# Inverse roots of channel norms: spread over the partitions by DMA instead of TensorE, in a fused audio kernel

### What is the reference?

```python
def _cnorm(x, g, b):
    m = jnp.mean(x, axis=1, keepdims=True)
    v = jnp.var(x, axis=1, keepdims=True, ddof=1)
    return (x - m) * jax.lax.rsqrt(v + EPS) * g[None, :, None] + b[None, :, None]

h = jax.nn.relu(_cnorm(_conv(x, conv0_w, conv0_b, 5, 3), n0_w, n0_b))
h = jax.nn.relu(_cnorm(_conv(h, conv1_w, conv1_b, 4, 2), n1_w, n1_b))
h = jax.nn.relu(_cnorm(_conv(h, conv2_w, conv2_b, 2, 1), n2_w, n2_b))
h = jax.nn.relu(_cnorm(_conv(h, conv3_w, conv3_b, 2, 1), n3_w, n3_b))
...
```

### What was edited?

The three bf16 parts, the selecting matrices and the 112 spreads are gone. The sync engine's queue stores the rows of roots in DRAM, two transfers a step, and then reads each row 128 times, as one transfer that fills a 128 x 512 fp32 tile in SBUF, into a ring of three such tiles. VectorE normalises from there. The two banks that the spreads had go to the outputs of convolutions 1 to 3, which now take turns over four banks and wait until the fourth tile back is moved out, where it was the second; convolution 0 keeps its two. The sync engine's other transfers, the rows of the first layer's statistics, are now issued step by step between the reads.

```diff
 
 VROWS = 32
 NRING = 3
+NWIDE = 3
 LOOP_FROM, LOOP_TO = 3, 15
...
 CONV_FIRST = (("wc23", [P, 2, 8, P], F32R), ("W0", [P, P], F32R), ("selV", [P, 2, VROWS], F32),
-              ("selB", [P, NTILE, P], BF16), ("RS", [P, T1], BF16), ("vs", [P, T1], F32), ("iv", [P, T1], F32),
-              ("rs", [P, T1], F32), ("rr", [P, T1], F32), ("mt", [P, T1], BF16))
+              ("vs", [P, T1], F32), ("iv", [P, T1], F32), ("rs", [P, T1], F32), ("RB", [P, NWIDE, T1], F32))
...
         sp.dma_start(TG[BW:BW + 1, :, :], bias_row).then_inc(tg_in, 16)
 
         sp.dma_start(wraw[:, :, :], a["wconv"]).then_inc(w_in, 16)
-        for group in range(NSETS):
-            if group:
-                load_x(group)
-            for k in range(NTAP):
-                m = group * NTAP + k
-                sp.wait_ge(low_ready, m + 1)
-                rows = scratch[k:2 * NTAP:NTAP, group * SET * T0:(group + 1) * SET * T0]
-                sp.dma_start(rows.rearrange("i (p t) -> p i t", p=P), row_slot(m).bitcast(F32)).then_inc(row_out(m), 16)
-
-        rows_stored(sp, NSETS - 1)
-        for dst, name in ((raw1, "mlp1"), (raw2, "mlp2")):
-            sp.dma_start(dst, a[name]).then_inc(mlp_in, 16)
+
+        def store(m):
+            group, k = divmod(m, NTAP)
+            sp.wait_ge(low_ready, m + 1)
+            rows = scratch[k:2 * NTAP:NTAP, group * SET * T0:(group + 1) * SET * T0]
+            sp.dma_start(rows.rearrange("i (p t) -> p i t", p=P), row_slot(m).bitcast(F32)).then_inc(row_out(m), 16)
+
+        def roots_stored(g):
+            sp.wait_ge(rs_done, g)
+            for turn in range(2):
+                sp.dma_start(roots_of[turn * GS:(turn + 1) * GS, :], rs[turn:P:VROWS, :]).then_inc(roots_out, 16)
+
+        def wide(g, n, tile):
+            at = norms_before(g) + n
+            group, turn = lane_of(tile)
+            if n == 0:
+                sp.wait_ge(roots_out, 32 * g)
+            until(sp, n_done, at - NWIDE + 1)
+            src = bass.AP(roots_of.tensor, roots_of.offset + (turn * GS + group) * T1, [(0, P), (1, T1)])
+            sp.dma_start(RB[:, at % NWIDE, :], src).then_inc(wide_in[at % NWIDE], 16)
+
+        for m in range(NTAP):
+            store(m)
+        load_x(1)
+
+        def step(g, par):
+            norms = list(enumerate(norm_tiles(g)))
+
+            def rows(place):
+                for m in rows_at(g, place):
+                    store(m)
+
+            def wides(first, end):
+                for n, tile in norms[first:end]:
+                    wide(g, n, tile)
+
+            if g == NSETS * SET_GROUPS - SET_GROUPS:
+                rows_stored(sp, NSETS - 1)
+                for dst, name in ((raw1, "mlp1"), (raw2, "mlp2")):
+                    sp.dma_start(dst, a[name]).then_inc(mlp_in, 16)
+            rows(0)
+            rows(1)
+            if g % SET_GROUPS == SET_GROUPS - 1 and set_at(g) + 1 < NSETS:
+                load_x(set_at(g) + 1)
+            if has(g, "batch"):
+                roots_stored(g)
+            wides(0, 3)
+            rows(2)
+            wides(3, 5)
+            rows(3)
+            wides(5, 7)
+            rows(4)
+
+        each_iteration(sp, step)
...
@@ -661,7 +703,7 @@
                 pull(ahead_steps, 3)
             if has(g, "batch"):
                 act.wait_ge(iv_done, g * 4)
-                until(act, parts_done, g * 4 - 6)
+                until(act, n_done, norms_before(g))
                 nc.scalar.activation(rs[:, :], iv[:, :], ACT.Sqrt).then_inc(rs_done, 1)
             if conv1:
                 for r in range(4):
@@ -803,10 +834,10 @@
         def normalise(g, par, n, tile):
             at = norms_before(g) + n
             slot = n % NRING
-            dve.wait_ge(spread, at + 1)
+            dve.wait_ge(wide_in[at % NWIDE], 16 * (at // NWIDE + 1))
 
             until(dve, relu_done, norms_before(g) + max(n - NRING + 1, 0))
-            nc.vector.tensor_tensor(N[:, slot, :], RB[norms_par(g, par, n)][:, :], sums_of(1 - par, tile), ALU.mult)\
+            nc.vector.tensor_tensor(N[:, slot, :], RB[:, at % NWIDE, :], sums_of(1 - par, tile), ALU.mult)\
                 .then_inc(n_done, 1)
 
         def split(g, par, n, tile):
@@ -874,24 +905,9 @@
                 low0(g * 4 + 3, 1, 0)
             if g >= NG:
                 pull(ahead_steps, 3)
-            if batch:
-                dve.wait_ge(rs_done, g)
-                nc.vector.tensor_copy(mt[:, :], rs[:, :]).then_inc(parts_done, 1)
-                dve.wait_ge(parts_done, g * 4 - 3)
-                nc.vector.scalar_tensor_tensor(rr[:, :], mt[:, :], minus[:, 0:1], rs[:, :], ALU.mult, ALU.add)\
-                    .then_inc(parts_done, 1)
             if conv1:
-                low0(g * 4 + 3, 1, 1)
-            if batch:
-                dve.wait_ge(parts_done, g * 4 - 2)
-                nc.vector.tensor_copy(mt[:, :], rr[:, :]).then_inc(parts_done, 1)
-                dve.wait_ge(parts_done, g * 4 - 1)
-                until(dve, spread, norms_before(g))
-                nc.vector.scalar_tensor_tensor(RS[:, :], mt[:, :], minus[:, 1:2], rr[:, :], ALU.mult, ALU.add)\
-                    .then_inc(parts_done, 1)
-            if conv1:
-                low0(g * 4 + 3, 1, 2)
-                low0(g * 4 + 3, 1, 3)
+                for r in range(1, 4):
+                    low0(g * 4 + 3, 1, r)
             if step_at(g, 2):
                 quadratic(step_at(g, 2))
             for m in rows_at(g, 3):
@@ -1047,29 +1063,13 @@
                 begun.add(group)
             mm.then_inc(var_done, 1)
 
-        def bcast(g, par, n, tile):
-
-            if n == 0:
-                pe.wait_ge(parts_done, g * 4)
-
-            until(pe, n_done, norms_before(g) + (n - 1))
-            nc.tensor.matmul(RB[norms_par(g, par, n)][:, :], selB[:, row_of(tile), :], RS[:, :], start=True, stop=True).then_inc(spread, 1)
-
         pe.wait_ge(psetup, 1)
         for r in range(4):
             conv0(0, r, 0)
...
@@ -1081,13 +1081,11 @@
                 if step_at(g, s):
                     f.update({9: lambda: turn(step_at(g, s)), 21: lambda: quad(step_at(g, s))})
                 if s == 3:
-                    return {**f, **dict.fromkeys((1, 6, 12, 18), spread_next)}
+                    return f
                 f = {**f, **{1 + 5 * r: lambda r=r: conv0(g * 4 + (s + 1), r, (s + 1) % RSLOTS) for r in range(4)}}
-                if s == 2:
-                    f[20] = spread_next
                 return f
 
-            in_conv3 = {2: spread_next, 4: lambda: patch(0), 9: lambda: patch(1), 10: spread_next}
+            in_conv3 = {4: lambda: patch(0), 9: lambda: patch(1)}
             in_conv2 = {3: lambda: patch(2), 8: lambda: patch(3)}
             if conv1_on:
                 conv1(g, 0, fills(0))
@@ -1954,12 +1946,12 @@
 
 def conv_bank_of(g, n):
 
-    return 2 + (convs_before(g) + n) % 2
+    return (2, 3, 5, 6)[(convs_before(g) + n) % 4]
 
 
 def left_before(g, n):
 
-    return max(convs_before(g) + n - 1, 0)
+    return max(convs_before(g) + n - 3, 0)
 
 
 SET_GROUPS = SET // GS
```

More of the change, by code:

```diff
@@ L134, in tiles_of @@
     return tiles(g) if isinstance(g, int) else full
-BASE = (("F", [P, B * T3], F32), ("cols", [P, NCOLS], F32), ("ident", [P, P], F32), ("minus", [P, 2], F32),
+BASE = (("F", [P, B * T3], F32), ("cols", [P, NCOLS], F32), ("ident", [P, P], F32),
         ("bc", [P, 3], F32))
@@ L152 @@
             ("onesC", [P, P], F32), ("w0", [RROWS, 2, P], F32), ("w0k", [RROWS, 4], F32), ("w0m", [RROWS, 2], F32),
-            ("w0t", [RROWS, 2, P], F32), ("w0p", [RROWS, P], F32R), ("part0", [RROWS, 3], F32),
-            ("rows_of", [P, NTILE], F32))
+            ("w0t", [RROWS, 2, P], F32), ("w0p", [RROWS, P], F32R), ("part0", [RROWS, 3], F32))
 TAPS = (("wraw", [P, 16, P], F32), ("wmean", [P, 16], F32))
@@ L339, in __init__ @@
         self.rs_done = sem("rs_done")
-        self.parts_done = sem("parts_done")
-        self.spread = sem("spread")
+        self.roots_out = sem("roots_out")
+        self.wide_in = [sem(f"wide_in{i}") for i in range(NWIDE)]
         self.n_done = sem("n_done")
@@ L395, in convolutions @@
 def convolutions(nc, a, sb, s, bank):
-    F, cols, ident, minus, bc, W1, wc1, R, wc23 = sb["F"], sb["cols"], sb["ident"], sb["minus"], sb["bc"], sb["W1"], sb["wc1"], sb["R"], sb["wc23"]
-    W0, selV, selB, RS, vs, iv, rs, rr, mt, A0 = sb["W0"], sb["selV"], sb["selB"], sb["RS"], sb["vs"], sb["iv"], sb["rs"], sb["rr"], sb["mt"], sb["A0"]
+    F, cols, ident, bc, W1, wc1, R, wc23 = sb["F"], sb["cols"], sb["ident"], sb["bc"], sb["W1"], sb["wc1"], sb["R"], sb["wc23"]
+    W0, selV, RB, vs, iv, rs, A0 = sb["W0"], sb["selV"], sb["RB"], sb["vs"], sb["iv"], sb["rs"], sb["A0"]
     Y1, sq1, A1, A2, N, AF, Y23, sq23, xs, XT0 = sb["Y1"], sb["sq1"], sb["A1"], sb["A2"], sb["N"], sb["AF"], sb["Y23"], sb["sq23"], sb["xs"], sb["XT0"]
@@ L401, in convolutions @@
```

(20 more changed lines are left out.)

### What does the profiler show before the change?

The page is one execution under the profiler, slowest core; times in us unless marked ns, Lnnn a source line. Parts: engine busy times, 40 slices in busy tenths (PEclk is TensorE's granted clock), DMA queues, the critical chain, the costliest instruction groups (busy, mean ns, idle before and its releaser), DMA issues.

```text
span 1134.9 us, 16264 instructions
## 1 busy us (share of the span) xinstructions
PE 1053.2 (93%) x5178; PEld 790.2 (70%) x5178; DVE 772.3 (68%) x1724; ACT 621.4 (55%) x1163; POOL 306.5 (27%) x764
## 2 busy tenths in 40 slices
PE   4298899999999999989999998999999999889998
PEld 3176666777766777767777775657777777678886
DVE  5756686686886687777668668764533647499983
ACT  2235555665665565675566566555344434467665
POOL 1511223121233211323222111000400503177841
PEclk9599999999999999999999999999999999999998
DMA  2511123101113101114111100002000000123222
GB/s 65 154 29 29 29 75 103 25 20 39 39 57 108 29 21 29 48 51 128 30 29 29 30 20 1 1 1 99 1 1 1 1 1 2 29 63 81 77 73 60
DMA packets 46787, 48.44 MB, mean 43 GB/s; under 512 B 14859, under 2 KB 43566, under 8 KB 44206
## 3 DMA queue, kind: packets, MB, share of 16 engines
q1 hardware_dynamic: 41058, 29.97, 8.8%
q0 software_dynamic: 5120, 17.31, 6.1%
q10 hardware_dynamic: 524, 0.12, 0.1%
HBM read 25.15 MB, written 13.63 MB: 34 GB/s over the span
## 4 chain that ended last, share of the span: by engine, by line
PE 74%; DVE 11%; ACT 6%; issue 4%; POOL 3%; DMA 1%; SPq 1%; ACTq 0%; DVEq 0%; POOLq 0%
PE bank L995 26%; PE bank L1420 18%; PE bank L1020 11%; PE bank L977 5%; PE bank L1045 3%; DVE A L799 2%; PE bank L1056 2%; PE bank L1872 2%; PE bank L962 2%; ACT A L595 1%; PE bank L1433 1%; DVE st L1656 1%; ACT sq L608 1%; POOL S L496 1%; DVE rr L881 1%
## 5 line engine op out<-in xcount | busy, mean ns | idle before, releaser
L995 PE MATMUL bank<-A,wc 128*128 128x512 f32 x1536 | 429.2, 411 | 0.0
L995 PEld LDWEIGHTS bank<-A,wc 128*128 128x128 f32 x1536 | 291.0, 191 | 70.4 <-ACT sq L608 6.7
L799 DVE SCALAR_TENSOR_TENSOR A<-bank,A 128x512 fp32r<-128x512 f32 x256 | 171.2, 682 | 128.9 <-ACT A L595 128.3
L595 ACT ACTIVATE A<-bank 128x512 fp32r<-128x512 f32 x256 | 149.0, 599 | 120.0 <-PE bank L977 116.1
L1420 PE MATMUL bank<-A,R 128*128 128x512 f32 x768 | 185.8, 395 | 3.1 <-ACT Y L1334 2.6
L1420 PEld LDWEIGHTS bank<-A,R 128*128 128x128 f32 x768 | 143.7, 188 | 40.3 <-ACT Y L1334 4.7
L1020 PE MATMUL bank<-A,wc 128*128 128x512 f32 x576 | 154.3, 407 | 3.6 <-DVE A L830 2.5
L977 PE MATMUL bank<-R,W 128*128 128x512 f32 x256 | 108.0, 425 | 42.4 <-DMA R<-scratch 24.2
L606 ACT ACTIVATE Y<-bank,bc 128x512 f32<-128x512 f32 x112 | 76.7, 685 | 118.6 <-PE bank L995 85.1
L1020 PEld LDWEIGHTS bank<-A,wc 128*128 128x128 f32 x576 | 108.6, 189 | 28.6 <-DVE A L830 3.4
L508 POOL DMA_DIRECT2D R<-scratch x64 | 34.2, 534 | 282.4 <-PE bank L977 278.0
(11 more groups left out here) (160 smaller groups left out, 1381.1 us busy)
## 6 DMA issues: line engine op xcount, KB each, us to landing
scratch<-S SPq DMA_DIRECT2D x44, 256.0 KB, 2.2
R<-scratch POOLq DMA_DIRECT2D x64, 176.0 KB, 3.3
GW<-wx SPq DMA_DIRECT2D x64, 129.0 KB, 2.2
R<-scratch POOLq DMA_DIRECT2D x64, 88.0 KB, 3.7
xs<-in_xpad SPq DMA_DIRECT2D x4, 642.5 KB, 5.7
wx<-in_wr SPq DMA_DIRECT2D x1, 2064.0 KB
out<-O SPq DMA_DIRECT2D x16, 128.0 KB, 2.0
wraw<-in_wconv SPq DMA_DIRECT2D x1, 1024.0 KB, 5.0
```

Source lines behind the costliest of these rows:

```text
L595: nc.scalar.activation(A0[:, slot, 0, r, 1:T1 + 1], P0[r % 2][:, :], ACT.Relu).then_inc(h0_high, 1)
L799: nc.vector.scalar_tensor_tensor(A0[:, slot, 1, r, 1:T1 + 1], P0[r % 2][:, :], 0.0, A0[:, slot, 0, r, 1:T1 + 1].bitcast(F32), ALU.max, ALU ...
L995: mm = nc.tensor.matmul(conv_bank(g, s)[:, :], wc1[:, w, tap, :], A0[:, s % 2, x, r, o:o + T1], start=(n == 0), stop=(n == 23))
```

### How fast was the old version?

| | before |
|---|---|
| median of 3 runs | 1139.81 us (1137.7 to 1141.76) |
| the profiled execution's own time | 1136.72 us |
| its span | 1134.9 us |
| PE (TensorE) busy | 1053.2 us, 93% |
| DVE (VectorE) busy | 772.3 us, 68% |
| ACT (ScalarE) busy | 621.4 us, 55% |
| POOL (GpSimd) busy | 306.5 us, 27% |
| mean granted TensorE clock | 0.976 of full speed |
| DMA | 48.44 MB, mean 43 GB/s |

### What happened to the run time?

Slower: a run takes 0.87% more time than it did.

The changed kernel took 1148.86 us (median of 4, 1146.49 to 1153.47) against 1138.76 us before: a ratio of 1.0087, 95% interval 1.0055 to 1.012. It is slower by about 10 us; 20 us less had been forecast.

What follows compares the result with a forecast made beforehand. TensorE was taken to set the pace in the steady state. Removing 112 spreads saves 25 us, less 5 us of waits for splits, so 20 us less: 1120 us, range 1106 to 1144.

Steps and rivals of the forecast that it cites:

- A spread is worth 0.23 us, 25 us in all: TensorE's stream: 1.37 us between spreads less five matmuls of 0.227 leaves 0.23 per spread, 25 us for 112.
- The four banks bring 0 to 2 us: Convolution outputs: four bank waits become looser, but TensorE hardly waits for them, so a gain of 0 to 2 us.
- That is about even: Root to first normalisation: store plus 256 KB read, 4.4 us and two issues, against 5.2 us before.
- I take off 0.3 us in each of 16 groups, 5 us: Second conv2: TensorE, arriving over 1 us earlier, waits for some last splits; 0.3 us per group, 5 us lost.
- The rival of the prediction: Reads over 2 us apart: TensorE waits 2 us per group, 32 against 25 saved, 1147 us; slower given 0.14.

### Why was the prediction wrong?

The main cause: the change trades some 24 us of TensorE's stream for a store and a read in a row, and these stand in a ring of waits (a chain that leads from one step's instructions back to the same ones of the next step) that was already as long as the stream. With the reads issued ahead of the roots and the row stores (the stores of the first layer's statistics, which the change puts between the reads in three steps) put last, everything else as changed, the kernel took 1122.9 us; the waiting for the store and the reads, and the row stores between them, thus cost 26.0 us of the changed kernel's 1148.9.

**A spread is worth 0.23 us, 25 us in all: right.** The kernel before with the 112 spreads left out (VectorE then normalised from the roots as they stood) took 1114.8 us against 1138.9, 24 us less, and an ordinary step (one without row stores) fell from 38.9 to 37.6 us. But without spreads to wait for, VectorE was done earlier too, and the ring got shorter by the same 1.3 us; so these 24 us are what the spreads are worth in both together, and no run takes them from TensorE's stream alone.

**The four banks bring 0 to 2 us: right.** With the convolutions' outputs put back on two banks the changed kernel took 1147.1 us, 1.0086 of before against 1.0087 with four. In the whole trace before, TensorE had waited 1.1 us for a bank.

**"That is about even": nearly right for the first tile, wrong for the fourth.** The prediction set a store and a read, 4.4 us and two issues, against 5.2 us from the root to the first normalisation. In an ordinary step it measured 5.6 us: 2.2 for the store with its issue, 3.4 for the read. The fourth tile is later: its read can be issued only when one of the three tiles for the rows comes free, and it takes another 3.5 us, so the fourth normalisation starts 9.9 us after the root, and started 9.1 us after it before. In a step with row stores between the reads it was 12.1 us. The Trainium skill ("DMA: Bandwidth & Descriptors", section "Anatomy of one DMA — SWDGE (gpsimd) path") puts a transfer at about 2.0 us plus its bytes at 436 GB/s, and lays most of the fixed part to the receipt of the last write. By that 256 KB would take an estimated 2.6 us. The reads here, which the sync engine's queue issues and not GpSimd's, took 3.0 us at least, 3.6 in the median and 6.4 at most, and the measurement decides.

**The failed step: "I take off 0.3 us in each of 16 groups, 5 us".** The prediction saw that the last split ends just ahead of its user and that TensorE would now come more than 1 us earlier, and still took off only 0.3 us. It treated the way from the roots to the splits as a latency with room in it. It is a ring: variances (the sums of squares), roots, normalisations, splits, the second half of convolution 2, the first convolution of the next step, and the variances again. Before, an ordinary step spent 29.2 us from the start of the variances to the end of the last split and 9.7 from there to the next variances. Two such parts add up to the step of 38.9 us in any kernel; that there was no room shows in the last split, which ended only about 0.3 us before its user began. All seven spreads lay in the part of TensorE's stream that runs beside the 29.2 us. Taking them out without shortening the ring only lets TensorE arrive earlier and wait: after the change the same two parts are 29.4 and 9.7 us, 39.1 in all. The waits of TensorE for splits rose from 2.5 to 25.7 us. So the term was not 5 us but some 34: the 24 that the spreads were worth, and 10 more. By the traces the ordinary steps of the stage came out even with before (0.5 us less in twelve of them together); what made the kernel slower were the three steps with row stores, 6.7 us, and the last two steps, 5.5 us. The prediction had a term for neither.

**That the latency does it, and not the traffic.** With the store's 2.2 us taken off the way and all reads and bytes left, the time fell by 12.3 us; with a second store put on the way, which adds 2.2 us and hardly any bytes, it rose by 53 us. Per step that is 3.0 us for 2.2 of latency; the rest came with a lower clock: the mean granted clock of that trace was 0.943 against 0.962. The row stores' place is a second part: put behind the reads, in the same kernel, they gave back 7.2 us (what GpSimd held up in the normalisations of these steps, up to 0.6 us each, included), and the changed kernel then took 1.0016 of before. What the reads and their three tiles add behind these two, 26.0 - 12.3 - 7.2 = 6.5 us, holds only if the parts add up, which was not tried. Between 1122.9 us and the 1114.8 without spreads and without reads lie 8 us; the refill of the three tiles, which still made the fourth normalisation wait 0.84 us in a step, is in them, and how much is traffic was not separated.

**The last steps.** There, with little other work for TensorE to put in between, both transfers stand open: after the change the chain of waits in one of them first has the wait for the read of the first tile, then that for the fourth, and then matmuls at about half their pace (0.46 us each, at a granted clock of 0.50 from 740 to 745 us). This stretch went from 31.1 to 36.7 us. With the reads ahead of the roots it took 26.7.

```profile
731.21 3.63 DMA RB<-roots
...
735.58 3.27 DMA RB<-roots
...
740.69 5.49 PE bank L1036 x12
```

**The rival of the prediction** (reads over 2 us apart, TensorE waits 2 us in each group, 1147 us) came out at nearly the right time by luck: the reads did not come too slowly one after the other (in an ordinary step the first three landed 0.7 and 1.1 us apart), but too late after what they waited for.

### What carries over to other kernels?

When an engine is busy for 99% of a stage, look whether a ring of waits through the other engines is just as long: follow it from one instance of a step's first instruction to the next, and see how long each result lies ready before it is used. Where that is next to nothing, as the 0.3 us here, taking work off the busy engine gives hardly more than that until the ring is shortened too. A trip through DRAM put two transfers in a row, here 2.2 and 3.4 us, in place of one matmul of 0.23 us and some VectorE work; it paid only in the run whose reads did not wait for the roots (1122.9 us), and that one fetched other values in their place. A tile for every row in place of three was not tried. Keep other transfers out of the way of such reads: moving four stores behind the reads in each of three steps was worth 7 us here.

### What did the runs show of the hardware that was not expected?

A wait cost more than its length. Windows of the changed kernel in the step with row stores (width, then busy time and instructions of TensorE's matmuls first; the granted clock stands third from the end): during the wait the granted clock is 1.00, and in the 4 us after it 0.57 and 0.58, between its two levels of 1.2 and 2.4 GHz, where 11 matmuls start instead of some 17. By the clock that is an estimated 1.7 us (4 x 0.425) on top of the wait of 3.37 us. Behind the 1.15 us wait of the ordinary step the clock stayed at 1.00.

```profile
333.00:336.00 3.00, 0.70 (x4) 0.23 (x2) 0.87 (x3) 0.13 (x2) 0.32 (x2) 1.00 0.90 301
...
337.00:339.00 2.00, 1.93 (x5) 1.54 (x6) 1.97 (x5) 0.99 (x2) 1.04 (x3) 0.57 0.41 145
339.00:341.00 2.00, 2.00 (x6) 1.57 (x6) 1.97 (x5) 1.35 (x2) 0.98 (x4) 0.58 0.04 8
341.00:343.00 2.00, 2.00 (x10) 1.58 (x10) 1.97 (x4) 1.51 (x3) 0.25 (x2) 1.00 0.02 4
```

With both operands in SBUF the normalisation and GpSimd held each other up. Minimum, median and maximum of the 112 normalisations in ns, before (the row in a bank) and after (the row in SBUF):

```profile
L809 DVE TENSOR_TENSOR N<-bank,Y x112: 678/690/693, 115.6 to 774.9; 128x512 f32<-128x512 f32 x112
```

```profile
L840 DVE TENSOR_TENSOR N<-RB,Y x112: 676/686/1289, 118.9 to 790.7; 128x512 f32<-128x512 f32 x112
```

The first normalisation of the step with row stores, from 329.03, took 1.3 us, and GpSimd's subtraction of a row ran beside it, from 329.04. The six normalisations of the trace that took 0.85 us or more all ran beside this subtraction, in the three steps with row stores. The other way round it shows more often: of GpSimd's 96 casts of borders (L572), the 35 that started during a normalisation took 512 to 647 ns each; before, with the row in a bank, 34 started during one and took 187 to 193 ns. The Trainium skill ("SBUF — State Buffer", section "SBUF: two separate sides") says that a VectorE operation with two SBUF inputs and a GpSimd operation that reads SBUF take a shared port in turns. The trace agrees, by these durations. The median normalisation did not change, so in the ordinary steps the delay is GpSimd's.
